# Five tiles through every expert in two passes, in place of four in one

## The diff under test

`TH`, the number of routed tiles, goes from [14, 14] to [13, 14], so that five tiles are dense: three of half 0, two of half 1. They go through the experts in two passes of 24 pieces, 384 columns (half 0) and then 256 (half 1), each with its own output bank, its own turn back, statistics and store. The work between the pieces is spread over 48 pieces, and parts of what came after the last piece (the weighing of group 6, the first pass's norm and add, the adds of groups 2 to 5) move between them.

```diff
-    TH = [TP - 2, TP - 2]
-
-    LEFT = [slice(0, TP - TH[0]), slice(TP - TH[0], GT)]
+    TH = [TP - 3, TP - 2]
+
+    D = HALVES * TP - sum(TH)
+    LEFT = [slice(0, TP - TH[0]), slice(TP - TH[0], D)]
+    PASS = [slice(n.start * P, n.stop * P) for n in LEFT]
+    WIDE = [n.stop - n.start for n in PASS]
...
-    FIXED = [(n * K // 2 // BODY - 1) * BODY for n in TH]
+    FIXED = [(-(-n * K // SLOTS) - 1) * BODY for n in TH]
...
-        LAST = [(0, TH[0], GH), (TP, TP + 2 * GT, GH + 2), (TILES, TILES + GT, GH + 3), (TP + 2 * GT, TP + 3 * GT, G),
-                (TP + 3 * GT, TP + TH[1], G + 1)]
+        LAST = [(0, TH[0], GH), (TP, TP + 2 * GT, GH + 3), (TILES, TILES + LEFT[0].stop, GH + 2), (TP + 2 * GT, TP + 3 * GT, G),
+                (TILES + LEFT[1].start, TILES + D, G + 1), (TP + 3 * GT, TP + TH[1], G + 2)]
...
(ScalarE)
-                if 19 <= e < 23:
-                    weighted(5, e - 19)
-                if e >= 18:
+                if 18 <= e < 25:
                     norm_last((e - 18) // 2, 0, e % 2)
-            for e in range(PIECES):
+                if e == 25:
+                    turned_back(0)
+                if e in (26, 28, 30, 32):
+                    weighted(5, (e - 26) // 2)
+                if e == 38:
+                    root_last(1)
+                    root_last(2)
+                if 40 <= e < 44:
+                    norm_last(4 + (e - 40) // 2, 1, e % 2)
+                if e in (44, 46):
+                    weighted(6, (e - 44) // 2)
...
+            for e in range(HALVES * PIECES):
                 act.wait_ge(d_gu, e + 1)
                 ge(act, d_act, e - 1)
-                act.activation(ps_dg[e % 2][:], ps_dg[e % 2][:], ACT.Silu).then_inc(d_silu, 1)
+                g = ps_dg[e % 2][:, 0:WIDE[e // PIECES]]
+                act.activation(g, g, ACT.Silu).then_inc(d_silu, 1)
                 between(e)
...
(VectorE)
-                if e in (20, 22):
+                if e in (20, 22, 24, 26):
                     add_last((e - 20) // 2)
-                if e == 23:
-                    sums(5, 0)
+                if e == 29:
+                    stats_d(0)
+                if e == 30:
+                    spread_d(0)
+                if 34 <= e < 38:
+                    sums(5, e - 34)
+                if e == 40:
+                    inverse_last(1)
+                if e == 41:
+                    inverse_last(2)
+                    norm_d(0)
+                if e == 42:
+                    add_d(0)
+                if e in (43, 44):
+                    weigh_in_6(2 * e - 86)
+                    weigh_in_6(2 * e - 85)
+                if e == 45:
+                    add_last(4)
+                if e == 46:
+                    add_last(5)
...
(TensorE)
-            for e in range(PIECES + 1):
-                if e < PIECES:
-                    q, m = e // 3, e % 3
+            for e in range(HALVES * PIECES + 1):
+                if e < HALVES * PIECES:
+                    n, q, m = e // PIECES, e % PIECES // 3, e % 3
...
-                    pe.matmul(ps_dg[e % 2][:], w1s[:, at], xd[:], start=True, stop=True)
+                    pe.matmul(ps_dg[e % 2][:, 0:WIDE[n]], w1s[:, at], xd[:, PASS[n]], start=True, stop=True)
...
-                    ins = pe.matmul(ps_out[:], w2p[:, e - 1, :], act_e[(e - 1) % 2][:], start=e == 1, stop=e == PIECES)
-                    ins.then_inc(d_y, 1)
+                    n, piece = divmod(e - 1, PIECES)
+                    pe.wait_ge(d_act, e)
+                    pe.matmul(ps_out[n], w2p[:, piece, :], act_e[(e - 1) % 2][:, 0:WIDE[n]],
+                              start=piece == 0, stop=piece == PIECES - 1).then_inc(d_y, 1)
+                if e == PIECES + 4:
+                    turn_back(0)
+            turn_back(1)
```

More of the change, by code:

```diff
@@ L58, in sandwich_kernel @@
         ps_xnT, ps_zi, ps_zr, ps_h, ps_x2T, ps_logit, ps_pos, ps_tab = bank
-        ps_dg, ps_du, ps_ds, ps_out, ps_turned = bank[0:2], bank[2:4], bank[4:6], bank[6], bank[7]
+        ps_dg, ps_du, ps_ds = bank[0:2], bank[2:4], bank[4:6]
+        ps_out = [bank[6][:, 0:WIDE[0]], bank[7][:, 0:WIDE[1]]]
+        ps_turned = [bank[6][:, 0:WIDE[0]], bank[7][:, WIDE[1]:2 * WIDE[1]]]
         ps_xbT, ps_gu, ps_aT, ps_y = (bank[2 * i:2 * i + 2] for i in range(4))
@@ L79, in sandwich_kernel @@
         PIECES = E * I // P
-        thirds, third = sb("thirds", [3 * E, GC], BF16), sb("third", [3 * E, GC], BF16)
+        thirds, third = sb("thirds", [3 * E, D * P], BF16), sb("third", [3 * E, D * P], BF16)
         owner3, owners = sb("owner3", [3 * E, E]), sb("owners", [3 * E, E, PART], BF16)
@@ L104, in sandwich_kernel @@
         xn, xnT = sb("xn", [P, GT, C]), sb("xnT", [C, GC])
-        ti, tr, at, at2, bq = (sb(n, [P, GC]) for n in ("ti", "tr", "at", "at2", "bq"))
+        pair = [sb(n, [P, 2 * GC]) for n in ("ti_tr", "at_at2")]
+        ti, tr, at, at2 = (n[:, i * GC:(i + 1) * GC] for n in pair for i in range(2))
+        bq = sb("bq", [P, GC])
         gated, gx, hT = sb("gated", [P, GC]), sb("gx", [P, GC]), sb("hT", [P, GC])
@@ L110, in sandwich_kernel @@
         rstd2, xn2T = sb("rstd2", [P, GT]), sb("xn2T", [C, GC])
-        xd = sb("xd", [C, GC])
+        xd = sb("xd", [C, D * P])
         PAD = 4
@@ L140, in sandwich_kernel @@
         act_e, up_e, s_e = [at, at2], [bq, gated], [xnT, xn2T]
-        share3 = xn[:].rearrange("p j c -> p (j c)")[:, 0:GT * 3 * E].rearrange("p (j n e) -> p j n e", j=GT, n=3)
-        share_all, share_left = xnT[0:3 * E, :], xn2T[0:3 * E, :]
+        share3 = xn[:].rearrange("p j c -> p (j c)")[:, 0:D * 3 * E].rearrange("p (j n e) -> p j n e", j=D, n=3)
+        share_all, share_left = (n[0:3 * E, 0:D * P] for n in pair)
         w2p = xn2_all[:, 0:PIECES, :]
-        accT, acc = gx, hT[:].rearrange("p (j c) -> p j c", j=GT)
-        comb, share, dsum, dinv = sb("comb", [P, GT, E]), sb("share", [P, GT, E]), sb("dsum", [P, GT]), sb("dinv", [P, GT])
+        accT = [gx[:, 0:WIDE[0]], hn[:, 0:WIDE[1] // P, :].rearrange("p j c -> p (j c)")]
+        acc = [hT[:, 0:WIDE[0]].rearrange("p (j c) -> p j c", c=C), hn[:, WIDE[1] // P:2 * WIDE[1] // P, :]]
+        comb, share, dsum, dinv = sb("comb", [P, D, E]), sb("share", [P, D, E]), sb("dsum", [P, D]), sb("dinv", [P, D])
         xn_all = yk[1][:].rearrange("p j k c -> p (j k) c")
-        st3, mv3, std3 = sb("st3", [P, GT, 6]), sb("mv3", [P, TILES + GT, 2]), sb("std3", [P, TILES + GT])
-        rstd3, shift3 = sb("rstd3", [P, TILES + GT]), sb("shift3", [P, TILES + GT])
-        LAST = [(0, TH[0], GH), (TP, TP + 2 * GT, GH + 2), (TILES, TILES + GT, GH + 3), (TP + 2 * GT, TP + 3 * GT, G),
-                (TP + 3 * GT, TP + TH[1], G + 1)]
+        st3, mv3, std3 = sb("st3", [P, GT, 6]), sb("mv3", [P, TILES + D, 2]), sb("std3", [P, TILES + D])
+        rstd3, shift3 = sb("rstd3", [P, TILES + D]), sb("shift3", [P, TILES + D])
+        st_d = [sb(f"st_d{n}", [P, w // P, 6]) for n, w in enumerate(WIDE)]
+        LAST = [(0, TH[0], GH), (TP, TP + 2 * GT, GH + 3), (TILES, TILES + LEFT[0].stop, GH + 2), (TP + 2 * GT, TP + 3 * GT, G),
+                (TILES + LEFT[1].start, TILES + D, G + 1), (TP + 3 * GT, TP + TH[1], G + 2)]
         LATE = [3, 4, 5, 6]
-        ORDER = [0, 1, 2, 3, G, 4, 5, 6, 7]
+        ORDER = [0, 1, 2, 3, G, 4, 5, G + 1, 6, 7]
         s_wi, s_wr, s_gate, s_small = sem("s_wi"), sem("s_wr"), sem("s_gate"), sem("s_small")
@@ L337, in _ @@
                 else:
-                    for h in range(HALVES):
-                        store(h * TP + TH[h], h * TP + TP)
+                    store((g - G) * TP + TH[g - G], (g - G) * TP + TP)
             sp.wait_ge(s_out, 16 * (G + HALVES))
@@ L670, in between, with turned_back @@
                     root_last(0)
-                if 19 <= e < 23:
-                    weighted(5, e - 19)
-                if e >= 18:
+                if 18 <= e < 25:
                     norm_last((e - 18) // 2, 0, e % 2)
-            for e in range(PIECES):
+                if e == 25:
[9 more added lines that the diff above has]
+                    weighted(6, (e - 44) // 2)
+            def turned_back(n):
+                act.wait_ge(d_y, PIECES * (n + 1))
+                act.copy(accT[n], ps_out[n]).then_inc(d_turn, 1)
+            for e in range(HALVES * PIECES):
                 act.wait_ge(d_gu, e + 1)
                 ge(act, d_act, e - 1)
-                act.activation(ps_dg[e % 2][:], ps_dg[e % 2][:], ACT.Silu).then_inc(d_silu, 1)
+                g = ps_dg[e % 2][:, 0:WIDE[e // PIECES]]
+                act.activation(g, g, ACT.Silu).then_inc(d_silu, 1)
                 between(e)
[L682 to L692, removed]
+            turned_back(1)
+            for j in range(by_act(7)):
+                weighted(7, j)
             root_last(3)
+            root_last(4)
             for n in range(2):
                 norm_last(6, 3, n)
[L696 to L699, removed]
+            root_last(5)
+            norm_last(7, 5, 0)
         @block.vector
```

(112 more changed lines are left out.)

## The computation

```python
x = x + _layernorm(recurrence(_layernorm(x)))          # gates by two 128x128 products, then a scan over time
h = _layernorm(x)                                       # 4096 x 128
scores = sigmoid(h @ gate_w.T)                          # E = 32 experts
_, topk_ids = top_k(scores + e_bias, 4)
topk_w = take_along_axis(scores, topk_ids, axis=1)
topk_w = topk_w / sum(topk_w, axis=1, keepdims=True)
combine = zeros((T, E)).at[arange(T)[:, None], topk_ids].add(topk_w)
g = einsum('th,ehi->tei', h, w1)                        # I = 96 per expert
u = einsum('th,ehi->tei', h, w3)
a = silu(g) * u * combine[:, :, None]
out = einsum('tei,eih->th', a, w2)
x = x + _layernorm(out)
```

## Where the time went without the edit

| | before |
|---|---|
| median of 3 runs | 344.56 us (343.72 to 346.21) |
| the profiled execution, its time | 345.45 us |
| its span | 343.7 us |
| PE busy | 265.1 us (77%) |
| DVE busy | 251.2 us (73%) |
| ACT busy | 216.1 us (63%) |
| POOL busy | 241.4 us (70%) |
| indirect scatters (L395), indirect gathers (L404) | 112 and 112 |

### Profiler output for the unedited kernel

The page is one execution under the profiler, slowest core; times in us unless marked ns, Lnnn a source line. Parts: engine busy times, 40 slices in busy tenths (PEclk is TensorE's granted clock), DMA queues, the critical chain, the costliest instruction groups (busy, mean ns, idle before and its releaser), DMA issues.

```text
span 343.7 us, 6422 instructions
## 1 busy us (share of the span) xinstructions
PE 265.1 (77%) x1410; PEld 195.5 (57%) x1411; DVE 251.2 (73%) x940; ACT 216.1 (63%) x537; POOL 241.4 (70%) x280
## 2 busy tenths in 40 slices
PE   4565486558555899999997999999999999997000
PEld 2233253434243789899886988888855555543000
DVE  3778789888998277786344588974466888879963
ACT  6938866898763555566554555555546666888751
POOL 4396777777777777777770577777777777777760
PEclk9985678987975599999999999999999999999655
DMA  4999999931111556677666799977542221114441
GB/s 106 322 308 287 279 267 313 292 110 49 46 47 60 151 167 197 186 217 222 199 191 180 177 252 270 249 193 207 155 116 53 53 52 48 51 50 116 124 118 48
DMA packets 85980, 56.09 MB, mean 163 GB/s; under 512 B 8352, under 2 KB 82368, under 8 KB 85952
## 3 DMA queue, kind: packets, MB, share of 16 engines
q1 hardware_dynamic: 58112, 31.11, 33.3%
q0 software_dynamic: 7168, 14.69, 15.3%
q10 hardware_dynamic: 20672, 9.97, 10.2%
HBM read 25.86 MB, written 29.88 MB: 162 GB/s over the span
## 4 chain that ended last, share of the span: by engine, by line
PE 46%; POOL 24%; issue 10%; DVE 9%; DMA 4%; ACT 2%; SPq 2%; ACTq 0%; POOLq 0%; DVEq 0%
POOL xs_dram L395 17%; PE bank L1542 12%; PE bank L1574 8%; POOL yk L404 7%; PE bank L1555 4%; PE bank L1614 4%; PE bank L1606 4%; PE bank L1611 4%; PE bank L1537 4%; DMA xb<-xs_dram 2%; PE bank L1410 1%; DVE yb L1084 1%; DVE act_a L1075 1%; SPq L295 1%; DMA wi_raw<-in_L_attn_Wi_dram 1%
## 5 line engine op out<-in xcount | busy, mean ns | idle before, releaser
L404 POOL DMA_INDIRECT yk<-ys_dram,row_ys x112 | 108.9, 972 | 45.0 <-issue 29.9
L395 POOL DMA_INDIRECT xs_dram<-xn_all,row_xs x112 | 112.3, 1002 | 37.1 <-issue 33.8
L1542 PE MATMUL bank<-w,xbT 128*128 x304 | 63.9, 334 | 1.0 <-ACT xbT L608 1.0
L1075 DVE TENSOR_TENSOR act_a<-silu,bank 128x192 f32<-128x192 f32 x76 | 26.7, 352 | 36.9 <-ACT silu L611 33.2
L608 ACT COPY xbT<-bank 128x256 f32<-128x256 f32 x76 | 28.2, 373 | 35.5 <-PE bank L1537 34.1
L1542 PEld LDWEIGHTS bank<-w,xbT 128*128 128x128 f32 x304 | 48.8, 194 | 1.4 <-issue 1.2
L1574 PE MATMUL bank<-w2s,aT 96*128 x304 | 48.3, 281 | 0.1
L1574 PEld LDWEIGHTS bank<-w2s,aT 96*128 96x128 f32 x304 | 39.8, 191 | 2.3 <-issue 1.7
L611 ACT ACTIVATE silu<-bank 128x192 f32<-128x192 f32 x76 | 25.2, 332 | 21.7 <-PE bank L1542 20.4
L1084 DVE COPY yb<-bank 128x256 f32<-128x256 f32 x76 | 32.0, 421 | 8.2 <-PE bank L1574 7.2
L1537 PE MATMUL bank<-ident,xb 128*128 128x128 f32 x152 | 31.2, 284 | 2.9 <-DMA xb<-xs_dram 2.2
(11 more groups left out here) (209 smaller groups left out, 481.2 us busy)
## 6 DMA issues: line engine op xcount, KB each, us to landing
xb<-xs_dram SPq DMA_DIRECT2D x152, 64.0 KB
ys_dram<-yb ACTq DMA_DIRECT2D x76, 128.0 KB
ys_dram<-zeros SPq DMA_DIRECT2D x2, 2560.0 KB, 15.1
xs_dram<-zeros SPq DMA_DIRECT2D x2, 2048.0 KB, 14.5
x_sb<-in_L_attn_x_dram SPq DMA_DIRECT2D x8, 256.0 KB, 5.3
xs_dram<-xn_all,row_xs POOLq DMA_INDIRECT x112, 3.2
yk<-ys_dram,row_ys POOLq DMA_INDIRECT x112, 2.6
w2s<-in_L_ffn_w_dram SPq DMA_DIRECT2D x1, 1536.0 KB, 16.6
```

Of the source, the lines that this page charges most:

```text
L395: pool.indirect_dma_start(out=xs[h], out_offset=bass.IndirectOffsetOnAxis(ap=row_xs[:, j, k:k + 1], axis=0), in_=xn2_all[:, j, :], in_offs ...
L404: pool.indirect_dma_start(out=yk[h][:, j - h * TP, k, :], out_offset=None, in_=ys[h], in_offset=bass.IndirectOffsetOnAxis(ap=row_ys[:, j, ...
L1075: dve.tensor_tensor(act_a[:, o, :, :], silu[:, o, :, :], ps_gu[o][:, 0:4 * I].rearrange("t (b w i) -> t b w i", b=2, w=2)[:, :, 1, :], ALU ...
L1542: ins = pe.matmul(ps_gu[o][:, b * 2 * I:(b + 1) * 2 * I].rearrange("t (w a i) -> t w a i", w=2, a=1), xbT[:, o, b, :], w13[:, :, bass.ds(e ...
```

## Timing with the edit

Run time went up by 1.3%.

The kernel after takes 349.86 us (median of 10 runs, 348.06 to 350.64), the kernel before 345.52 us in as many: a ratio of 1.0127, 95% interval 1.0101 to 1.0152. It is slower by 1.3%. The profiled execution took 348.77 us, its span is 347.0 us (343.7 before).

What follows compares the result with a forecast made beforehand. GpSimd's gathers and the dense stage beside them were taken as bounds. Starting near 246.5, the stage's 86 us end at 332.5; 14 to 15 us behind it make a span of 346.5 and a time of 347.5 us, range 341 to 353.

Steps and rivals of the forecast that it cites:

- the outcome called likeliest: Whole kernel: a time within 1% of before, chance 0.43, against 0.20 for faster and 0.37 for slower by over 1%.
- The dense stage: Two passes of 24 pieces: about 82 us on TensorE and VectorE each, plus 4 of mutual waits, 86 in all.
- The strongest rival named: Dense stage: VectorE's interleaved work stalls TensorE in nearly every piece, 92 us of stage, 353 us; slower by over 1%, 0.37.
- The front of the path: GpSimd ahead of half 0's first block: four scatters fewer, 5.1 us off, priced as gathers.
- The round: Half 0's steps: ten rounds before, probably nine with 13 tiles; four steps fewer are some 6.5 us more gained.
- Half 1's scatters: They then end last, so half 1 gains less: dense stage starts 4 to 5 us earlier, near 246.5, last gather near 320.
- Behind the stage: After the dense stage: group 6's sums, statistics, group 7, inverses, norms, adds and the store, 14 to 15 us.

## Review

### Why the prediction missed the outcome

The prediction was 347.5 us, most likely within 1% of before, in a range of 341 to 353. The time lies in the range, 2.4 us above the forecast, but it is clear of 1%: the outcome called likeliest did not come.

**The main cause.** The end passed from GpSimd's gathers to the dense stage. One routed tile less is a gain by itself: with it alone, in the old single pass and with the fifth tile left out, the kernel took 335.8 us where before took 345.1, and the last gather was issued 13.6 us earlier. Taking the fifth tile through all experts in two passes cost 14.0 us on top of that (349.9). That stage went from 66.1 to 91.5 us and had only the time up to the last gather to grow into: in the kernel after it ends 14.5 us behind the issue of the last gather (335.4 and 320.9), in the one with the single pass 10.5 us ahead of it (309.2 and 319.7).

**The dense stage, the step that failed.** It was put at 86 us: 82 of products, shares and start, and 4 for two full engines, TensorE and VectorE, that wait for each other. It took 91.5. The products were right: 24 pieces of three at 384 and at 256 columns, at 1.94 and 1.30 us per piece. The waits were mis-sized, and they were not those of two full engines: VectorE was put at 82 us as well, but was busy 73.0 of the 88.7 us from 243.9 to 332.6. Undisturbed, three pieces take 5.98 us in the first pass (1.94 + 1.93 + 2.11, the third with a product of the shares) and 4.06 in the second (1.30 + 1.29 + 1.47). That would be 78.8 us from first to last third product, of which there are 23 intervals in each pass and 1.8 us at the border; the trace shows 87.4, so 8.6 us went to waits and what followed them, for 4. (With 3.4 us ahead of the first third product and 0.7 for the last one, 78.8 is 82.9, for the 82 put down.) In the single pass of 512 columns the same working gives 61.0 us and the trace 60.7: there the work between the pieces cost nothing. The largest wait is at piece 38, where ScalarE takes two square roots and has to load its function table twice. With Identity in their place, which needs no load, the stage was 2.2 us shorter and the kernel took 347.6 us, 2.3 less by the medians and 1.5 by the means. The rest, about 6 us, lies at pieces where ScalarE's weighing or VectorE's sums stand between two of a piece's operations; it was read from the trace and not taken away in a run. The measured time less the 5.5 us by which the stage was too long would be 344.4 us, within 1% of before (an estimate).

**The strongest rival named,** that VectorE's work between the pieces stalls TensorE in nearly every piece (92 us of stage), had the length of the stage, but not its form. TensorE waited for VectorE in 8 places and 5.0 us in all between 243 and 333 us, 1.8 of them behind ScalarE's table loads, and most pieces of the first pass went undisturbed. With 128 of its 256 columns in the second pass the kernel took 341.9 us, so 15.5 us of products gave 7.9. In the undisturbed pieces that was not VectorE either: between 306 and 311 us of that kernel TensorE was busy 5.00 of 5.00 us, its weight loads 4.75, and VectorE 3.64.

**The front of the path.** Four scatters less were to start half 0's blocks 5.1 us earlier. The first load of blocks is issued 2.1 us earlier, at 108.2 us for 110.3. The scatters no longer ended last there; the table of block rows did, which VectorE writes at 106.1 to 106.4 us in the kernel after (105.0 to 105.3 before) and the loads need. The first product on a block starts only 0.6 us earlier (111.66 for 112.28), as TensorE is at the gate's products until 111.9. So the dense stage's earlier start, 7.2 us, must come mostly from the four steps of the next paragraph.

**The round.** Ten rounds for half 0, and probably nine with 13 tiles, held: 76 steps became 72. The stage started at 243.9 us, 2.6 earlier than the 246.5 put down. Half 1's scatters had been expected to hold it up; the last one ended at 173.6 us, well before half 0's blocks were stored (the first gather, which needs them, starts at 183.0); the last gather came at 320.9 for "near 320".

**Behind the stage** 14 to 15 us were counted; it was 11.6. The sum took 14.0 of them, so this gave back 2.4 us and the earlier start 2.6: 5.0 of the 5.5 us by which the stage was too long. The span was forecast at 346.5 and came to 347.0. The remaining 1.9 us lie between spans and times: the profiled execution took 1.8 us more than its span where 1.0 was added, and the median lies 1.1 us above that execution. The sum came near by luck, as errors cancelled in it, and not because its steps were right.

**What stays open.** Two passes cannot be priced apart from the fifth tile's columns. With 256 columns in each pass the kernel took 344.0 us (13 and 14 routed) and 354.8 us (14 and 14), 8.2 and 9.4 us more than the single pass of 512. But those runs have a wait of their own, of 4.5 and 8.4 us of TensorE for rows not yet gathered, which the kernel after lacks, as its wider first pass comes there later. With 13 and 14 routed tiles this wait and the half clock after it account for 6.5 of the 11.4 us of stage that did not come back when the fifth tile's 15.5 us of products were left out (the time fell by 5.9); the rest was read from single pieces, and no run moved the weighing to test it.

### What to carry to other kernels

When work moves from one path to another, compare where the two paths end, not how busy they are: here the receiving stage had some 16 us before the gathers ended and gained 7 by starting earlier, but lost 12.4 as the gathers themselves ended earlier, and then grew by 25. Splitting a pipelined loop into more and narrower pieces uses up the slack that hid other work in its engines' program order; look for each piece's longest interleaved item (a table load, a weighing that waits for a gather), and price it by what the next piece needs. Do not price a narrower piece by its columns alone either: at 128 columns it took 0.92 to 1.1 us, where the products scaled from 256 give 0.65. And a change that is good in one part (335.8 us with one routed tile less) should be timed without its counterpart before the two are put together.

### What the runs showed of the hardware

A switch of ScalarE's function table costs the load and no more here: the silu ends at 316.41 us, the load runs from 316.43 to 317.71, the square root starts at 317.72, and it is the same on the way back (318.23 to 319.51, then the silu at 319.52). The Trainium skill, in "ScalarE: Activation LUTs", section "What ACT_TABLE_LOAD costs", gives 1283 ns for the load and 1380 ns of drain with it, 2.66 us for a switch. The load agrees at 1.28 us; the drain is not in these rows, which have gaps of 0.02 us, and the measurement decides: 1.3 us for a switch, 2.6 for both. What the pair costs TensorE depends on the slack beside it: the same pair stands around one square root in the first pass, at 278.28 and 279.90 us, and TensorE waited 0.52 us behind it at 384 columns, and 1.80 us behind the one at 256, with two square roots.

The granted clock of TensorE went to 0.50, its 1.2 GHz level, after it had stood for 1.8 us at 319.0 to 320.8 in an otherwise full stage, and was back at 1.00 by 325 us; the products of those 3 us took twice their time. A wait of 4.5 us in the run with 256 columns in each pass was followed by the same doubling (1.06 us for 0.59, granted clock 0.50). But no rule follows from that: in the same run the other stop, also of 1.80 us behind the table loads, was followed by none (granted clock 1.00 from 293.3 to 330.6 us), nor were the four waits of 0.3 to 0.5 us in the first pass of the kernel after. What decides between the two outcomes no run here shows. Where the half clock came it cost little: from the third product ahead of the stop on, the seven intervals between third products took 14.6 us with it, 14.0 with the stop and full clock, and 12.4 in the kernel without the loads. The stop is 1.6 of these 2.2 us and the half clock 0.6, as part of the slower products was made up at pieces later in the pass.
